# Zero products ahead of the first tokens, an early SiLU table, and two weight roundings moved behind the first SiLUs

### Which function is being tuned?

```python
x = L0_attn_x                                   # 32 x 256 x 128
xn = _layernorm(x)
x = x + L0_attn(xn) + L0_ffn(xn)                # 16 heads of 8; 8 experts + 4 zero experts, top 2
xn = _layernorm(x)
x = x + L1_attn(xn) + L1_ffn(xn)                # 4 retention layers; 8 experts + shared one

def L0_ffn(x):                                  # 256 hidden units an expert
    logits = einsum('btd,ed->bte', x, gate_w) + expert_bias
    w = softmax(top_k(logits, 2))
    h = silu(einsum('btd,efd->btef', x, w1))    # "up0"
    y = einsum('btef,edf->bted', h, w2)         # "down0"
    return einsum('bte,bted->btd', w[:8], y) + sum(w[8:]) * x
```

### Which lines change?

TensorE multiplies a zeroed tile 20 times (128x128 by 128x512, bf16) into PSUM bank 5, which no piece uses yet, before it waits for the first load. VectorE zeroes the tile as its first instruction. ScalarE does one SiLU of a single column as its first instruction behind that load. The rounding of chunk 2 moves behind the SiLU of up0 piece (0, 0, 0), that of chunk 3 behind the SiLU of piece (0, 0, 1).

```diff
+WARMING = 20
...
+        idle = sb("idle", [P, TOK], BF16)
...
         def _(pe):
             mm = nc.tensor.matmul
+            pe.wait_ge(idle_zeroed, 1)
+            for i in range(WARMING):
+                mm(bank[5], idle[:, 0:P], idle[:, :], start=True, stop=True)
             pe.wait_ge(start_in, 16)
...
                 elif kind == "turn0":
                     turn0(piece, *n)
-                    if n[0] == 0:
-                        round_up0(2)
-                elif kind == "logits0":
-                    if n[0] == 0:
-                        round_up0(3)
                 elif kind == "up0":
                     silu0(piece, *n)
+                    if n == [0, 0, 0]:
+                        round_up0(2)
+                    elif n == [0, 0, 1]:
+                        round_up0(3)
...
             act.wait_ge(start_in, 16)
+            fetch(ACT.Silu, 1)
             round_up0(0)
             round_up0(1)
...
             V = nc.vector
+            V.memset(idle[:, :], 0.0).then_inc(idle_zeroed, 1)
             V.memset(rc[64:P, :], 0.0).then_inc(rest_zeroed, 1)
```

More of the change, by code:

```diff
@@ L398, in program @@
         values_zeroed, wide_zeroed, rest_zeroed = sem("values_zeroed"), sem("wide_zeroed"), sem("rest_zeroed")
+        idle_zeroed = sem("idle_zeroed")
         fold_ps, fold_copied = sem("fold_ps"), sem("fold_copied")
```

### Where does the old version spend its time?

The page is one execution under the profiler, slowest core; times in us unless marked ns, Lnnn a source line. Parts: engine busy times, 40 slices in busy tenths (PEclk is TensorE's granted clock), DMA queues, the critical chain, the costliest instruction groups (busy, mean ns, idle before and its releaser), DMA issues.

```text
span 401.0 us, 8459 instructions; the slowest of 8 cores (396.0 to 401.0 us)
## 1 busy us (share of the span) xinstructions
PE 360.1 (90%) x3168; PEld 279.1 (70%) x3168; DVE 279.2 (70%) x859; ACT 210.7 (53%) x388; POOL 155.1 (39%) x181
## 2 busy tenths in 40 slices
PE   1699988989999889898899999999999999999984
PEld 0467767656777665577688777777768777788774
DVE  2355998344798931568778787788779787787754
ACT  1546323756531186542455666655765667656552
POOL 4400341001020000053647567556666576564340
PEclk9989989999998998999899999999999999999999
DMA  6995000000000000000000000000000000000000
GB/s 161 396 330 178 1 2 2 2 2 0 2 0 2 1 2 2 2 2 2 2 0 2 2 2 0 2 2 2 0 2 0 2 2 2 2 1 16 15 1 28
DMA packets 3769, 11.73 MB, mean 29 GB/s; under 512 B 272, under 2 KB 2576, under 8 KB 3472
## 3 DMA queue, kind: packets, MB, share of 16 engines
q1 hardware_dynamic: 3728, 11.18, 8.6%
HBM read 10.66 MB, written 0.52 MB: 28 GB/s over the span
## 4 chain that ended last, share of the span: by engine, by line
PE 28%; DVE 19%; issue 5%; ACT 4%; POOL 1%; POOLq 0%; DVEq 0%
PE ps L774 6%; DVE Pr L1464 6%; PE ps L847 4%; PE ps L557 4%; PE ps L801 4%; DVE st L1220 3%; PE ps L545 2%; PE ps L784 2%; DVE xh L1229 2%; ACT hT L1009 1%; DVE hf L1378 1%; DVE acc L1387 1%; DVE mv L1224 1%; PE ps L549 1%; ACT Vr L1030 1%
## 5 line engine op out<-in xcount | busy, mean ns | idle before, releaser
L557 PEld LDWEIGHTS ps<-s_ffn,hf 128*128 128x128 f32 x544 | 69.2, 195 | 18.4 <-issue 11.7
L557 PE MATMUL ps<-s_ffn,hf 128*128 128x128 f32 x544 | 75.1, 283 | 7.7 <-ACT hf L915 3.1
L1108 POOL TENSOR_TENSOR ln_v<-mv,s_start 128x2 f32<-128x2 f32 x40 | 7.8, 196 | 146.6 <-DVE mv L1224 145.8
L1154 POOL TENSOR_TENSOR rr<-rv,s_start 128x16 f32<-128x16 f32 x16 | 46.3, 2895 | 28.4 <-DVE rv L1479 28.4
L1464 DVE TENSOR_TENSOR Pr<-ps,s_attn 128x512 f32<-128x512 f32 x64 | 39.7, 684 | 15.5 <-PE ps L801 15.5
L549 PE MATMUL ps<-xnT_high,up_high 128*128 128x512 f32 x88 | 46.1, 523 | 3.3 <-DVE hf L1378 1.4
L915 ACT ACTIVATE hf<-ps 128x512 f32<-128x512 f32 x32 | 19.0, 598 | 44.8 <-PE ps L551 44.7
L1036 ACT ACT_TABLE_LOAD x31 | 39.8, 1283 | 0.6
L551 PE MATMUL ps<-xnT_high,low_ffn 128*128 128x512 f32 x88 | 35.8, 407 | 0.0
L550 PE MATMUL ps<-xnT_low,up_high 128*128 128x512 f32 x88 | 35.7, 406 | 0.0
L774 PE MATMUL ps<-s_attn,hT 128*128 128x256 f32 x128 | 31.0, 385 | 0.0
(11 more groups left out here) (145 smaller groups left out, 765.4 us busy)
## 6 DMA issues: line engine op xcount, KB each, us to landing
s_attn<-w_attn SPq DMA_DIRECT2D x1, 3402.0 KB, 20.0
s_ffn<-w_ffn SPq DMA_DIRECT2D x1, 2944.0 KB, 27.5
s_ffn<-w_ffn SPq DMA_DIRECT2D x2, 768.0 KB, 10.4
s_attn<-w_attn SPq DMA_DIRECT2D x1, 580.5 KB, 8.0
x_in<-x SPq DMA_DIRECT2D x2, 256.0 KB, 9.6
s_ffn<-w_ffn SPq DMA_DIRECT2D x2, 256.0 KB, 7.0
out<-R SPq DMA_DIRECT2D x4, 128.0 KB, 1.9
xh<-w_fold SPq DMA_DIRECT2D x1, 320.0 KB, 10.3
```

Source lines behind the costliest of these rows:

```text
L557: last = mm(dst[:, i * P:(i + 1) * P], lhs[j][:, k * P:(k + 1) * P], rhs_blocks[j], start=(j == 0), stop=(j == n - 1))
L1154: G.tensor_tensor(rr[:, :], rv[:, :], W["minus_half"][:, :], ALU.pow).then_inc(var_root, 1)
```

### How long did it take before?

| | us |
|---|---|
| time, median of 3 (range) | 402.31 (400.77 to 402.43) |
| profiled execution, its time | 402.79 |
| its span, slowest core (5) | 401.0 |
| spans of the 8 cores | 396.0 to 401.0 |
| TensorE busy | 360.1 (90%) |
| VectorE busy | 279.2 (70%) |
| ScalarE busy | 210.7 (53%) |
| GpSimd busy | 155.1 (39%) |

### What did the forecast say?

The prediction took TensorE to be bound by ScalarE at the start. An earlier down0, a faster TensorE pace and a wait for a load gave 402.3 - 4.1 - 0.6 + 0.9 = 398.5 us, range 395.8 to 401.2 us.

### Faster or slower?

Faster: a run takes 0.7% less time than it did.

| | before | after |
|---|---|---|
| ratio of the time, after to before (95%) | | 0.993 (0.9903 to 0.9957) |
| undisturbed executions, us | 400.77 to 403.30 | 399.03 and 399.35 |
| profiled span, slowest core, us | 401.0 | 397.5 |
| spans of the 8 cores, us | 396.0 to 401.0 | 394.8 to 397.5 |

The median of all four executions after is 405.71 us only because in two of them a die ran at a lower clock, and those two are left out of every comparison. The change makes the kernel faster by 0.7%, about 2.8 us.

What follows compares the result with a forecast made beforehand.

Steps and rivals of the forecast that it cites:

- The first down0 product begins 4.1 us earlier: Start of the kernel: with table load and one rounding out of the way, down0 begins at about 15.7 us, not 19.79.
- the landing of chunk 2's weights: ScalarE at the start: its rounding waits for weights, ends at 15.14 us as before; second SiLU ends about 0.57 us later.
- The table load's 1.28 us: ScalarE before the first SiLU, at 17.36 us: the change was to put this load into ScalarE's idle time.
- TensorE's level is raised by the zero products, worth 0.6 us: Matmuls behind down0: a higher clock level saves 0.23 us each, 1 to 1.5 us; half counted, 0.6 us.
- 0.9 us are given back at the load of layer 1's experts: Weights landing at about 36.9 us make ScalarE wait about 2.8 us; mostly hidden by TensorE and VectorE, 0.9 us lost.

### Why was the prediction right or wrong?

The predicted time was 398.5 us (395.8 to 401.2); the ratio of 0.993 puts the changed kernel at about 399.6 us. The direction and the size were right, and two terms of the sum were not.

The main cause of the measured gain is the order on ScalarE: the roundings of chunks 2 and 3 no longer stand ahead of the first SiLU. Moving these two roundings alone, with no zero products and no early table load, gave a ratio of 0.9914 (0.9877 to 0.9952), all that the whole change gave. The two roundings were not moved one by one, so how they share the gain is open.

Step by step:

- *The first down0 product begins 4.1 us earlier.* Right in size, and in its mechanism on half of the cores. It began 3.7 us earlier in the mean (16.1 against 19.8 us), since the second SiLU stood behind one rounding instead of two and a table load; with the roundings moved alone it came at 16.9 us. The prediction had the landing of chunk 2's weights as what ends last. That was so on cores 1, 3, 6 and 7, where ScalarE waited 0.2 to 1.0 us for them; on the four others they were there already, and the SiLUs waited for TensorE's up0 products at the lower clock. The table load's 1.28 us were counted as part of the merit of the early one-column SiLU. They go away with the order alone: in the kernel with only the roundings moved, the load ran from 10.62 to 11.90 us and ScalarE waited for TensorE after it until 14.05 us.
- *TensorE's level is raised by the zero products, worth 0.6 us.* This term failed in its cause: the faster pace behind down0 came, but not from the zero products. There the second and third up0 matmul took 0.63 us on all eight cores before and 0.39 to 0.40 us on all eight after, and also in the changed kernel without the zero products and with the roundings moved alone: with ScalarE's new order TensorE no longer stands still ahead of down0 and reaches the higher level through its own products. On the three cores (2, 4, 5) where nothing held VectorE, the way from the first down0 to the first row maximum took 19.1 us against 20.6 us before, so an estimate for the pace is up to 1.5 us. The zero products by themselves gave a ratio of 1.0 (0.9973 to 1.0027), and the changed kernel without them 0.9914 (0.9884 to 0.9944). The level they raised did not last (on core 6 a product that took 0.40 us at 11.18 us took 0.63 us at 12.05 us). The Trainium skill, "TensorE: Matmul & The Clock Gate", Part 1, lists these two states, 1.2 and 2.4 GHz, with the lower one again after idleness; the granted clock of 0.50 behind a stretch of 4 us with 0.93 us of work agrees. What they did bring, a first down0 0.8 us sooner than without them, was down to 0.3 us at the first row maximum. Whether they would pay with the hold told below out of the way is open: no run has the hold removed and the zero products left out.
- *0.9 us are given back at the load of layer 1's experts.* This term failed too. The wait is there, 0.3 to 2.6 us on every core of the changed kernel, but the 3.5 us won by the first row maximum are still 3.9 us at the first exponential behind it: in the changed kernel the wait was hidden. Of these 3.9 us only 3.1 us arrive at the end of the span: the part behind the first exponential took 330.4 us in the changed kernel and 329.1 to 329.6 us in the kernel before and the four others that were measured. The granted clock behind 66 us, read in stretches of 8 us, was 0.991 in the mean of the cores after, 0.993 before and 0.993 to 0.995 in the others; 0.002 of 330 us is an estimate of 0.7 us, so this may be where they went, but no run isolates it.
- *Not foreseen: a hold between GpSimd and VectorE.* ScalarE's new order makes GpSimd's split of chunk 3 and VectorE's expert weights fall together, since both now follow ScalarE's rounding within 0.3 us. VectorE's TENSOR_SCALAR of 128x4 took 2.6 to 2.7 us on five of the eight cores instead of 0.20 us or less, and TensorE waited 1.8 to 2.5 us on these five for the sum behind it. With the split put off until those weights were done it took 0.17 to 0.21 us on six cores, and the first row maximum came 1.1 us sooner (0.3 us of it from a first down0 that came sooner in that execution). What the hold costs the whole kernel is not settled: with the split put off the ratio to the kernel before was 0.9897 (0.9857 to 0.9938), which overlaps the changed kernel's 0.993 (0.9903 to 0.9957). The Trainium skill, "SBUF — State Buffer", Who interferes with whom, says that VectorE and GpSimd share a pair of ports, that such an operation can take it, and that whoever comes first keeps it for a whole instruction; the trace agrees: in the run with the later split, on a core where the two still met, VectorE's instruction ended at 17.73 us and GpSimd's at 17.70 us.

That the total came out near the forecast is partly luck: the pace rose for another reason than the one given, the load's 0.9 us were not taken, and the hold, which was not in the sum, ate into the rest.

### What carries over to other kernels?

In an engine's queue, an operation that waits for a load must not stand ahead of one whose input is ready and whose output another engine needs: look for the idle time of the consumer and read what stood in the producer's queue. Empty products to raise TensorE's clock were worth nothing by themselves here: with the old order nothing waited for the products that followed, and a sparse stretch lay between. Check first whether the kernel's own work raises the clock in time. When work is moved forward, look at what it now coincides with, above all operations of GpSimd beside small ones of VectorE, and at loads that had slack only because everything was late.

### What did the runs show of the hardware that was not expected?

The granted clock's record needs its neighbour: from 12 to 16 us core 5 of the kernel without zero products has

```profile
12.00:16.00 4.00, 4.00 (x13) 3.22 (x13) 1.81 (x19) 1.68 (x3) 0.27 (x1) 1.00 1.00 305
```

a granted clock of 1.00, while its matmul of 512 columns took 0.63 us at 13.23 us, as at 1.2 GHz, and 0.39 us at 15.66 us. With the zero products the same stretch shows 0.50. So mean clocks over a whole span do not compare here: the first 20 us read 0.83 to 0.91 in the changed kernel and 1.00 on all eight cores of the one without zero products, whose products there were not faster. At the start of a trace the durations of like matmuls are the safer sign of the level.

A GpSimd operation of 1.8 us and the clearing of 0.95 us that followed it at once held two VectorE instructions of 4 elements a partition to the end of the clearing (19.46 against 19.43 us), the first of them at more than ten times its own length (2.61 against 0.20 us).
